# Four moves at the seams of two attentions: a division from PSUM, a first unit in halves, an earlier projection, an earlier square

## The diff under test

**The last division.** For sequence 3 of either attention ACT's copy to `head_raw` is gone; DVE waits for PE's sums and reads bank 6 in both its instructions. In the tree phase this division moves ahead of the first decisions. `sum_values` counts three copies of sums for each attention now in place of four.

```diff
 class HeadsAttention:
+        self.out_at = 4 if follows else 5
     def softmax(self, dve, i):                # clipped case; the other likewise
-            if i in (0, 1, self.UNITS - 1):
+            if i == 0:
+                for g, done in enumerate((buf.half_below, buf.below_ready)):
+                    nc.vector.tensor_tensor(out=below[:, g], in0=below[:, g],
+                                            in1=bc(largest[:, g], 2, KEYS),
+                                            op=ALU.subtract).then_inc(done, 1)
+            elif i in (1, self.UNITS - 1):
...
     def tensor(self, pe):
-            if i == 5:
+            if i == out_at:
                 self.turn_heads(pe, 0)
             turn_powers(i, 1)
             sum_values(i, 0)
-            if i == 5:
+            if i == out_at:
                 self.project_out(pe, 0)
...
         if self.follows:
-            chip.keep_clock(pe, 3, self.SCORES)
+            chip.keep_clock(pe, 2, self.SCORES)
             sum_values(6, 0)
+            chip.turn(pe, self.p + 1, 0, BESIDE)
             turn_powers(7, 0)
...
         turn_powers(7, 1)
         sum_values(6, 1)
-        chip.turn(pe, self.p + 1, 0, BESIDE)
+        if not self.follows:
+            chip.turn(pe, self.p + 1, 0, BESIDE)
         sum_values(7, 0)
...
     def scalar(self, act):                    # exps
+            if i == 0:
+                act.wait_ge(self.buf.half_below, self.run + 1)
+                nc.scalar.activation(powers[:, 0:QUAD, :], buf.below[:, 0, 0:QUAD, :], ACT.Exp,
+                                     scale=self.SCALE)
+                act.wait_ge(self.buf.below_ready, self.unit(0) + 1)
+                nc.scalar.activation(powers[:, QUAD:, :], buf.below[:, 0, QUAD:, :], ACT.Exp,
+                                     scale=self.SCALE).then_inc(self.buf.powers_ready, 1)
...
-            if i == 5:
+            if i == self.out_at:
                 self.take_heads(act, 0)
             elif i == self.UNITS - 2 and self.follows:
                 exps(self.UNITS - 1)
             take_powers(i, 1)
+            if i == (6 if self.follows else 7):
+                chip.take_turned(act, self.p + 1, 0, BESIDE)
             if i == 7:
-                chip.take_turned(act, self.p + 1, 0, BESIDE)
...
-            if i % 2:
+            if i in (1, 3, 5):
                 take_sums(i // 2)
     def divide(self, dve, j):
-        dve.wait_ge(self.buf.sums_taken, self.seq(j + 1))
-        nc.vector.reciprocal(buf.inverse[:, j % 2, :], buf.raw[:, j % 2, :, HEAD_DIM])\
+        if j < SEQS - 1:
+            dve.wait_ge(self.buf.sums_taken, (SEQS - 1) * self.run + j + 1)
+            raw = buf.raw[:, j % 2, :, :]
+        else:
+            dve.wait_ge(self.buf.heads_summed, QUADS * self.seq(j + 1))
+            raw = self.chip.bank[:, self.SUMS, 0:QUADS * self.WIDTH].rearrange(
+                "p (h c) -> p h c", h=HEADS)
+        nc.vector.reciprocal(buf.inverse[:, j % 2, :], raw[:, :, HEAD_DIM])\
...
     def vector(self, dve):
-            elif i == 5:
+            elif i == self.out_at:
                 self.add(dve, 0)
-            elif i == 6:
+            elif i == self.out_at + 1:
                 chip.normalise(dve, self.p + 1, 0)
 class TreeFFN:
+        self.before.divide(dve, SEQS - 1)
         decisions(0)
-        self.before.divide(dve, SEQS - 1)
 class MoeFFN:
+        product(0, 0)
         chip.keep_clock(pe, 3, self.PARTS)
         chip.turn(pe, self.p, 1, BESIDE)
-        product(0, 0)
...
-        for n in range(3, self.C):
+        rectify(0, 3)
+        square_shared(0)
+        for n in range(4, self.C):
             rectify(0, n)
-        square_shared(0)
```

More of the change, by code:

```diff
@@ L709, in softmax @@
             nc.vector.tensor_reduce(largest, below, AX.X, ALU.max).then_inc(buf.largest_ready, 1)
-            if i in (0, 1, self.UNITS - 1):
+            if i == 0:
+                dve.wait_ge(buf.largest_ready, self.unit(i) + 1)
+                dve.wait_ge(buf.below_ready, self.unit(i))
+                for g, done in enumerate((buf.half_below, buf.below_ready)):
[3 more added lines that the diff above has]
+            elif i in (1, self.UNITS - 1):
                 dve.wait_ge(buf.largest_ready, self.unit(i) + 1)
@@ L717, in softmax @@
             dve.wait_ge(buf.largest_ready, self.unit(i) + 1)
-            nc.vector.tensor_tensor(out=below, in0=scores, in1=bc(largest, 3, KEYS),
-                                    op=ALU.subtract).then_inc(buf.below_ready, 1)
+            if i == 0:
+                for g, done in enumerate((buf.half_below, buf.below_ready)):
+                    nc.vector.tensor_tensor(out=below[:, g], in0=scores[:, g],
+                                            in1=bc(largest[:, g], 2, KEYS),
+                                            op=ALU.subtract).then_inc(done, 1)
+            else:
+                nc.vector.tensor_tensor(out=below, in0=scores, in1=bc(largest, 3, KEYS),
+                                        op=ALU.subtract).then_inc(buf.below_ready, 1)
     def subtract(self, pool, i):
@@ L821, in sum_values @@
                 else:
-                    pe.wait_ge(self.buf.sums_taken, self.seq(j))
+                    pe.wait_ge(self.buf.sums_taken, (SEQS - 1) * self.run + j)
                 if j == self.context.padded:
@@ L861, in tensor @@
             self.context.make_bias(pe)
+        out_at = self.out_at
         for i in range(self.UNITS - 2):
@@ L904, in exps @@
         def exps(i):
-            act.wait_ge(self.buf.below_ready, self.unit(i) + 1)
+            if i:
+                act.wait_ge(self.buf.below_ready, self.unit(i) + 1)
             if i >= 2:
@@ L912, in exps @@
                 powers = powers[:, 0:HEADS // 2 * KEYS].rearrange("p (h k) -> p h k", k=KEYS)
-            nc.scalar.activation(powers, buf.below[:, i % 2, :, :],
-                                 ACT.Exp, scale=self.SCALE).then_inc(self.buf.powers_ready, 1)
+            if i == 0:
+                act.wait_ge(self.buf.half_below, self.run + 1)
[4 more added lines that the diff above has]
+                                     scale=self.SCALE).then_inc(self.buf.powers_ready, 1)
+            else:
+                nc.scalar.activation(powers, buf.below[:, i % 2, :, :], ACT.Exp,
+                                     scale=self.SCALE).then_inc(self.buf.powers_ready, 1)
         def take_powers(i, g):
```

5 lines of the change are left out of this document (3 added, 2 removed).

## The program it belongs to

```
x = x + heads(ln(x), ctx)      # q,k,v: 16 heads of 8; weights = softmax(q k / sqrt 8)
x = x + tree(ln(x))            # logits > 0 decide the path; silu(logits) on the path, times W_out
x = x + heads2(ln(x), ctx)     # scores clipped to +-100, masked; softmax; projection wo, bias bo
x = x + moe(ln(x))             # sigmoid scores, top 4 of 16 by groups; relu(x W1)^2 W2;
                               # plus the shared expert relu(x Ws1)^2 Ws2 for every token
```

## Baseline

| | us |
|---|---|
| median of 3 runs | 211.2 |
| lowest and highest | 209.54, 211.2 |
| the profiled execution: its time | 209.63 |
| its span on the slowest core (core 5), and on all cores | 207.8; 206.3 to 207.8 |

### Profiler output for the unedited kernel

One profiled execution on the slowest core, in us unless ns is written; L12 is line 12 of the kernel. 1 busy time (PEld: TensorE's weight loads), 2 busy tenths in 40 slices (PEclk: granted clock), 3 DMA queues, 4 the chain that ended last, 5 costly groups with the idle time before them and its releaser, 6 DMA issues.

```text
span 207.8 us, 3575 instructions; the slowest of 8 cores (206.3 to 207.8 us)
## 1 busy us (share of the span) xinstructions
PE 192.0 (92%) x1165; PEld 152.6 (73%) x1165; DVE 139.7 (67%) x479; ACT 108.2 (52%) x288; POOL 52.1 (25%) x102
## 2 busy tenths in 40 slices
PE   8789998899999979998979999999999898999993
PEld 5568988678888757887766756967878677467773
DVE  2595666596687898877577764367556676786733
ACT  2656557644444837656477433566755550361341
POOL 8463541010010124541010011201203016273120
PEclk9999999999999999999699999999999999999999
DMA  5941995000000000000000000000000000000001
GB/s 99 292 153 36 301 305 177 5 0 0 3 0 0 2 0 3 2 2 0 3 0 2 0 3 0 0 0 0 3 0 2 2 3 0 0 0 3 2 0 50
DMA packets 4546, 7.55 MB, mean 36 GB/s; under 512 B 1763, under 2 KB 3555, under 8 KB 4144
## 3 DMA queue, kind: packets, MB, share of 16 engines
q1 hardware_dynamic: 4528, 7.33, 12.3%
HBM read 6.71 MB, written 0.26 MB: 34 GB/s over the span
## 4 chain that ended last, share of the span: by engine, by line
PE 63%; DVE 20%; issue 5%; POOL 5%; ACT 5%; POOLq 0%; DVEq 0%; ACTq 0%
PE bank L1081 7%; PE bank L1100 6%; PE bank L682 5%; PE bank L836 4%; PE bank L1457 4%; PE bank L1427 4%; PE bank L2175 2%; ACT slots_powers L1927 2%; PE bank L806 2%; PE bank L277 2%; PE bank L230 2%; DVE head_below L704 2%; DVE xn L268 2%; DVE head_largest L709 2%; PE bank L1091 2%
## 5 line engine op out<-in xcount | busy, mean ns | idle before, releaser
L230 PE MATMUL bank<-idle 128*128 128x256 bf16 x182 | 24.6, 284 | 1.0 <-POOL rms_eps L377 1.0
L255 POOL TENSOR_TENSOR ln_shifted_var<-ln_mean_var,ln_eps 128x2 f32<-128x2 f32 x16 | 3.2, 202 | 74.3 <-DVE ln_mean_var L249 72.9
L230 PEld LDWEIGHTS bank<-idle 128*128 128x128 bf16 x182 | 18.4, 102 | 4.6 <-POOL rms_eps L377 1.0
L1152 ACT ACTIVATE wide<-bank,w_tree_in 128x256 f32<-128x256 f32 (+1 forms) x32 | 13.6, 473 | 13.4 <-DVE tree_decide L1186 13.3
L682 PE MATMUL bank<-x_own_kT,head_qT 128*128 128x308 f32 x64 | 19.4, 427 | 0.7 <-DVE head_below L718 0.6
L924 ACT COPY head_powersT<-bank 128x384 f32<-128x384 f32 (+1 forms) x32 | 13.6, 435 | 12.2 <-PE bank L806 10.1
L836 PE MATMUL bank<-x_placed_v,head_powersT 128*128 128x36 f32 (+1 forms) x140 | 18.4, 271 | 0.0
L836 PEld LDWEIGHTS bank<-x_placed_v,head_powersT 128*128 128x128 f32 (+1 forms) x140 | 17.9, 194 | 0.3
L1081 PE MATMUL bank<-xnT,w_tree_in 128*128 128x256 f32 (+1 forms) x64 | 16.9, 383 | 0.0
L1100 PE MATMUL bank<-wide,w_tree_out 128*128 128x256 f32 (+1 forms) x64 | 16.5, 379 | 0.0
L1197 DVE SCALAR_TENSOR_TENSOR wide<-bank,w_tree_in,wide 128x256 f32<-128x256 f32 (+1 forms) x32 | 14.0, 479 | 1.1 <-PE bank L1091 0.2
(11 more groups left out here) (269 smaller groups left out, 422.9 us busy)
## 6 DMA issues: line engine op xcount, KB each, us to landing
w_moe<-in_moe SPq DMA_DIRECT2D x1, 1184.0 KB, 11.2
w_tree_in<-in_tree_in SPq DMA_DIRECT2D x1, 1029.0 KB, 9.4
w_tree_out<-in_tree_out SPq DMA_DIRECT2D x1, 1024.0 KB, 6.0
w_gated<-in_gated SPq DMA_DIRECT2D x1, 584.0 KB, 12.2
w_slots<-in_slots SPq DMA_DIRECT2D x1, 580.0 KB, 8.1
w_masks<-in_masks SPq DMA_DIRECT2D x1, 335.8 KB, 9.8
w_x<-in_x SPq DMA_DIRECT2D x1, 323.5 KB, 6.7
x_stream<-in_x SPq DMA_DIRECT2D x2, 128.0 KB, 4.0
```

The source lines that it names most:

```text
L230: self.nc.tensor.matmul(self.bank[:, bank, cols(0)], self.idle[:, :], self.idle[:, 0:1].broadcast_to([128, PAIR * TOK]), start=True, stop= ...
L1152: nc.scalar.activation(self.act_of[0:m, k % self.BUFFERS, cols(g)], bank[0:m, self.IN + k % self.IN_BANKS, cols(0)], ACT.Silu, bias=b_in[0 ...
```

## Measured

The edit saved 1.4% of the run time.

The changed kernel takes **207.31 us** in the median (207.05 to 208.90) where the kernel before took 210.88 beside it: a ratio of 0.986, with an interval of 0.982 to 0.990. The profiled execution took 207.11 us. The 208.90 is an execution whose core 5 took 207.1 us at a granted clock of 1.000, beside 205.0 to 205.2 on the others; so it was no fall of the clock, and what it was stays open.

What follows compares the result with a forecast made beforehand. Bound: a chain of waits mostly on PE, with DVE at block seams, plus about 1.0 us of clock. -0.8 + 0.1 - 0.55 = -1.25 us, 208.4 from 209.63; with rarer falls, forecast 208.6, 8-in-10 range 207.2 to 210.7.

Steps and rivals of the forecast that it cites:

- unit 4: Second attention: heads turned and projected in unit 4, next block's normalisation directly behind unit 7's last subtraction; 0.55 us off.
- the halves: Both attentions, first softmax: subtraction and exponential in two 308-column instructions; 0.1 us on, between 0.2 off and 0.2 on.
- the product and square: Experts: PE's product ahead of the second transposes, ACT's square in an idle stretch; 0, between 0.2 off and 0.2 on.
- The division at the tree: End of first attention: division starts when sums are done, head turn directly behind the logits; 0.8 us off, bounds 0.3 to 0.87.
- The bank read: Last division: reading sums from the bank instead of SBUF priced at zero, against the skill's 0.065 us more per instruction.
- The division and the product in the experts: Experts: division still finds DVE taken, 0, at best 0.1 us; product moved ahead of second transposes, 0.
- The clock: Experts' start: without the 0.71 us stand the clock falls more rarely, worth 1.0 to 1.5 us on the slowest core.
- no fall at all: Rival: all gains and no clock fall anywhere on the slowest core, 207.4 us; chance 0.08.
- The forecast case: Whole kernel: gains of 1.25 us and rarer falls at the experts, 207.4 to 209.4, time 208.6; chance 0.47.
- Unit 4 gives nothing: Rival, second attention: turn holds PE and ACT over 0.2 us longer, 0.7 us off remain, 208.9 or 210.5; chance 0.13.
- the longer stretch at 1.2 GHz: Rival: clock falls under unit 6 or 7 on all cores into hidden products, 211.9 or 213.4 us; chance 0.10.
- Falls as often as before: Rival: clock falls unchanged, only 1.25 us won, 208.4 to 209.95, median 209.5; chance 0.22.

Runs made afterwards that it cites:

- experiments 2 and 3: 2: changed kernel, first pair projected in unit 5 again, 210.46 us; 3: kernel before plus six filler matmuls ahead of next block's first transposes, 208.60 us.
- experiment 1: The changed kernel run again in two sets with nothing changed: 207.49 us (ratio 0.982) and 207.19 us (0.986) against the kernel before.

## Afterwards

### Where the prediction was right and where not, step by step

Where the full clock's 1.1 to 1.2 us come from, by mean spans with one part undone: the division 0.61, unit 4 0.35 (from 12 core spans), the halves 0.12, the product and square 0.05, together 1.13 us. The prediction had 0.8, 0.55, -0.1 and 0, together 1.25. The sum was nearly right, three of its terms were not; that it comes out so close is luck, since the halves did 0.22 us better than forecast while the division and unit 4 fell short by 0.19 and 0.20.

- **The division at the tree: right mechanism, 0.8 taken, 0.61 measured**, inside the bounds. Turn, division and decision came as worked out. The failed step is "PE makes a logits pair and a count in between and can project at about 39.13". Those four logits take 1.32 us, where four at this place took 1.03 before (38.83, core 5), because the weight load of the last two waits 0.42 us for ScalarE's silu: the silu starts where the forecast had it, and PE, now earlier, runs into it. Counted from the first logits, the projection comes 0.70 us earlier, and in the spans 0.61 is left.
- **The bank read: zero was right.** 0.26 and 0.29 us against 0.25 and 0.29. Nor is there a difference between starts: from reciprocal to multiply 0.30 us from the bank (37.28 to 37.58), 0.29 from SBUF. The 0.065 us for each that the prediction estimated from the Trainium skill ("VectorE: DVE Perf Modes", the TRN2 errata) aren't there.
- **The division and the product in the experts: both zeros right.** The division's reciprocal starts at 100.22, right behind that of the scores (99.83, 0.35 us long); the distance from up products to second transposes changed by 0.01 us.
- **The halves: the step was wrong in what it left out.** Forecast was 0.1 us more. On the path that was right in sign and small in size (0.18 us in the medians and 0.24 in the spans, against 0.14). But in the changed kernel they gain, 0.12 us in the span, which is 0.36 less 0.24, and 0.29 in the median, because with two more VectorE instructions a 0.36 us stand some 85 us later is gone. The prediction went through the neighbourhood of the edit and not through stands with no releaser, of which the trace before had this one.
- **Unit 4: right mechanism, 0.55 taken, 0.35 measured.** From the normalised input of the unit's start (77.62 before, 77.47 after), the last subtraction comes 0.89 us later (0.86 forecast) and the normalisation 1.42 earlier (1.4). (How the 0.86 comes about the prediction doesn't show: the stand, the turn and the projection that it names add up to 1.22, less an overlap that it leaves open.) The failed step is the stretch behind it, "the sums of unit 7 start at 98.0. The router's product follows 0.6 behind". The next block's transposes now stand ahead of unit 6's last four sums, and the row at 97.45 has those four first, which the prediction doesn't name, and then unit 7's first six. Set on the forecast's time (0.15 us on, 77.62 less 77.47), unit 7's sums begin at about 98.13, an estimate from 97.45 and the 0.53 us that the four took before (96.92, core 5), and the router's product runs at 98.80: 0.13 us later than forecast, and 0.67 behind and not 0.6. So of 0.55 us 0.35 arrive.
- **The clock: right cause, wrong amount.** The 0.71 us stand was named as what the fall follows, and experiments 2 and 3 show it from both sides. But the forecast took the fall to become rarer and priced it at 1.0 to 1.5 us. It vanished but for the one execution told in experiment 1: 0 of 472 core spans in all kernels that lack the stand. Its price is 1.6 to 2.0 us between the means, and the slowest core pays more: 209.4 on average in the first set against 206.56, 2.8 us. In seven of those eight executions the slowest core had a mean clock of 0.982 or 0.983, where most fallen ones had 0.989 to 0.992. The case that came was the rival "no fall at all", given 0.08, whose 207.4 the measured 207.31 meets. The forecast case, a clock that falls more rarely, had 207.4 to 209.4 and misses it by 0.1 us; only the wide range, with its lower end at 207.2, holds it.
- **The rivals.** "Unit 4 gives nothing" and the longer stretch at 1.2 GHz didn't come; the changed kernel's profile shows no granted clock below 1.00 in any stretch from 94 to 112 us on any core. "Falls as often as before" is what experiment 2 does.

### What to carry to other kernels

Before costing an edit, list TensorE's stands and look at the granted clock behind each: a stand that waits for another engine anyway can cost nothing by itself and 2 us by the clock, as the one of 0.71 us did here, and a few matmuls into it, where nothing is ready, may buy that back without the rebuild (2.1 of 3.6 us here, in two lines). Not every stand does this, so try it by filling. Where a result goes through a copy and then queues behind other work, the two may have to go together: here one of them alone gave at most 0.05 us, and the copy put ahead of the queue made it worse. And when an edit gives another time than its neighbourhood explains, compare the rows marked "issue" on every engine over the whole span before trusting it; two idle instructions at the start tell an edit's own worth from where it pushed the rest.

### What the hardware showed that wasn't expected

- TensorE's clock fell to half behind a stand of 0.71 us in an otherwise busy stretch, on 169 of 288 core executions of the two kernels that have it and leave it empty, and on none of 472 without it (one core of a further execution, 0.983, may be an exception); stands of 0.83 us some 8 us later, 0.87 us at the tree and 1.10 to 1.29 us at the start of the second attention brought no fall. What tells them apart stays open.
- A VectorE stand of 0.36 us with no releaser, 160 us into the program, comes and goes with two instructions at its start. That it is the fetching of instructions would fit, and isn't shown.
